# Expert layer: a wide down product summed by VectorE, and image 5's gate logits moved ahead of the tile loop

## What was changed

The down product of a tile becomes two matmuls of 512 columns (the high part of the hidden tile against the high and the low part of w2 side by side) and two of 256 columns (low against high); ScalarE copies the first half of the PSUM bank to SBUF, and VectorE adds the second half to it. Image 5's normalisation and gate logits move from the first steps of the loop to the opening, and the routing steps of group 0 come two steps earlier. In the opening the transposes of image 3 come ahead of the moments products of image 4.

```diff
         BESIDE = (
-            {"normal0": {0: 5}, "normal1": {0: 5}, "logits0": {1: 5}, "logits1": {2: 5},
-             "shift": {3: 2}, "exp": {4: 2}, "choose0": {5: 2}, "choose1": {6: 2}, "choose2": {7: 2}, "choose3": {8: 2},
-             "choose4": {9: 2}, "prefix": {10: 2}, "place0": {11: 2}, "place1": {12: 2},
+            {"shift": {1: 2}, "exp": {2: 2}, "choose0": {3: 2}, "choose1": {4: 2}, "choose2": {5: 2}, "choose3": {6: 2},
+             "choose4": {7: 2}, "prefix": {8: 2}, "place0": {9: 2}, "place1": {10: 2},
              "turn": {1 + i: 16 + i for i in range(8)},
-             "tiles0": {14: 1}, "tiles1": {16: 1}, "tiles2": {18: 1}, "tiles3": {20: 1},
-             "pads0": {17: 1}, "pads1": {19: 1}, "pads2": {21: 1}, "pads3": {23: 1}},
+             "tiles0": {12: 1}, "tiles1": {14: 1}, "tiles2": {16: 1}, "tiles3": {18: 1},
+             "pads0": {15: 1}, "pads1": {17: 1}, "pads2": {19: 1}, "pads3": {21: 1}},
...
-                def y_out(n):
+                def y_first(n):
                     act.wait_ge(sem("down_done"), n + 1)
                     if n >= 3:
                         act.wait_ge(sem(f"y_stored{n % 3}"), 16 * (n // 3))
-                    nc.scalar.activation(y[:, n % 3, :], y_ps(n)[:, 0:C], ACT.Copy).then_inc(sem("y_ready"), 1)
+                    nc.scalar.activation(y[:, n % 3, :], y_ps(n)[:, 0:C], ACT.Copy).then_inc(sem("y_half"), 1)
...
                     if step >= 2:
-                        y_out(step - 2)
+                        y_first(step - 2)
...
+                def y_sum(n):
+                    dve.wait_ge(sem("y_half"), n + 1)
+                    tt(y[:, n % 3, :], y_ps(n)[:, C:2 * C], y[:, n % 3, :], ALU.add).then_inc(sem("y_ready"), 1)
...
                 place1(1)
+                for k in range(KC):
+                    normal(5, k)
                 x_low(0)
...
                         h_low(step - 1)
+                    if step >= 2:
+                        y_sum(step - 2)
                     if step < T:
                         parts(beside(step, NAMES))
...
                     for f in range(KC):
-                        for r, (a, c) in enumerate(PRODUCTS):
-                            ins = nc.tensor.matmul(y_ps(n)[:, 0:C], ht[:, n % 2, c, f, :],
-                                                   w2[:, f, bass.ds(e, 1), a * C:(a + 1) * C].rearrange("p e f -> p (e f)"),
-                                                   start=(f == 0 and r == 0), stop=(f == KC - 1 and r == 2))
+                        nc.tensor.matmul(y_ps(n), ht[:, n % 2, 0, f, :], w2[:, f, bass.ds(e, 1), :].rearrange("p e f -> p (e f)"),
+                                         start=(f == 0), stop=False, skip_group_check=True)
+                    for f in range(KC):
+                        ins = nc.tensor.matmul(y_ps(n)[:, 0:C], ht[:, n % 2, 1, f, :],
+                                               w2[:, f, bass.ds(e, 1), 0:C].rearrange("p e f -> p (e f)"), start=False,
+                                               stop=(f == KC - 1), skip_group_check=True)
                     ins.then_inc(sem("down_done"), 1)
...
                 logits(3, ALL)
+                for q in range(4):
+                    turn(3, q)
                 means(4)
                 variances(4)
-                for q in range(4):
-                    turn(3, q)
                 logits(4, ALL)
                 means(5)
                 variances(5)
                 prefix(1)
+                logits(5, ALL)
                 pe.wait_ge(sem("rows_ready"), 16)
                 pe.wait_ge(sem("slots_ready"), 2)
                 turn_x(0)
```

## What the kernel has to compute

```python
logits = x @ gate_w.T
probs = jax.nn.softmax(logits.astype(jnp.float32), axis=-1)
rw, sel = jax.lax.top_k(probs, TOP_K)            # 2 of 8 experts
rw = rw / jnp.sum(rw, axis=-1, keepdims=True)
combine = jnp.sum(jax.nn.one_hot(sel, E, dtype=x.dtype) * rw[..., None], axis=1)
for e in range(E):
    h = jax.nn.gelu(x @ w1[e].T, approximate=False) * (x @ w3[e].T)
    out = out + combine[:, e:e + 1] * (h @ w2[e].T)
```

## Where the time went without the edit

| | |
|---|---|
| time, median of 3 | 4672.52 us (4653.04 to 4677.3) |
| profiled execution: time / span | 4677.3 us / 4674.4 us |
| busy in the span | PE 3866.6 us (83%), DVE 3227.8 (69%), ACT 1863.2 (40%), POOL 1705.3 (36%) |
| mean granted clock of TensorE | 0.884 of full |
| six 512-column matmuls per tile (L1524) | 243.4 us busy, first start 1393.8, last 1829.8 us |
| six 256-column matmuls per tile (L1544) | 142.3 us busy, first start 1405.3, last 1833.7 us |

### Its profile

One profiled execution on the slowest core, in us unless ns is written; L12 is line 12 of the kernel. 1 busy time (PEld: TensorE's weight loads), 2 busy tenths in 40 slices (PEclk: granted clock), 3 DMA queues, 4 the chain that ended last, 5 costly groups with the idle time before them and its releaser, 6 DMA issues. The chain is left out here.

```text
span 4674.4 us, 76246 instructions
## 1 busy us (share of the span) xinstructions
PE 3866.6 (83%) x27248; PEld 1963.6 (42%) x27296; DVE 3227.8 (69%) x4128; ACT 1863.2 (40%) x3203; POOL 1705.3 (36%) x2099
## 2 busy tenths in 40 slices
PE   2888887888659997499995999999998679858976
PEld 1433433333158885377773233233332423332322
DVE  7677887787765555665672778787887558636754
ACT  1312222222025443100000678787886258516730
POOL 0122221222244345121220556565665336425620
PEclk6889888899659998799997889999999869978977
DMA  0000000000065456323324999999996699579922
GB/s 29 10 27 28 19 18 19 27 27 18 17 209 173 160 181 213 103 91 114 100 97 117 230 218 250 228 229 229 244 241 179 155 216 234 107 122 224 245 93 99
DMA packets 343953, 624.16 MB, mean 134 GB/s; under 512 B 177996, under 2 KB 230028, under 8 KB 337444
## 3 DMA queue, kind: packets, MB, share of 16 engines
q1 hardware_dynamic: 318868, 547.22, 44.7%
q10 hardware_dynamic: 12432, 38.55, 4.4%
q0 software_dynamic: 12288, 33.57, 2.2%
HBM read 463.71 MB, written 155.45 MB: 132 GB/s over the span
## 5 line engine op out<-in xcount | busy, mean ns | idle before, releaser
L2058 POOL TENSOR_SCALAR g_kw<-g_kw 128x512 f32<-128x512 f32 x1536 | 956.7, 647 | 712.7 <-ACT g_kw L2040 653.1
L2040 ACT ACTIVATE g_vw<-ps,l_index 128x512 f32<-128x512 f32 x1536 | 970.6, 685 | 294.4 <-PE ps L2100 294.0
L2077 DVE SCALAR_TENSOR_TENSOR g_prod<-g_vw,ps 128x1024 f32<-128x1024 f32 x768 | 903.2, 1218 | 260.2 <-PE ps L2115 260.0
L2100 PE MATMUL ps<-g_coord,l_spread 80*128 80x512 f32 x1920 | 690.2, 458 | 128.8 <-DMA g_coord<-coords 124.6
L2100 PEld LDWEIGHTS ps<-g_coord,l_spread 80*128 80x128 f32 x1920 | 318.6, 198 | 836.3 <-ACT g_vw L2040 655.2
L1916 PE MATMUL ps<-o_planes,o_w 128*128 128x512 f32 x2304 | 571.2, 410 | 29.8 <-DVE o_planes L1816 16.3
L2115 PE MATMUL ps<-g_kw,g_img 32*32 32x512 f32 x12288 | 474.4, 632 | 58.4 <-DVE g_prod L2077 23.1
L1916 PEld LDWEIGHTS ps<-o_planes,o_w 128*128 128x128 f32 x2304 | 441.6, 192 | 153.4 <-issue 16.4
L2066 DVE TENSOR_SCALAR g_kw<-g_rows,l_index 128x1536 f32<-128x1536 f32 x384 | 390.1, 1016 | 141.0 <-DMA g_rows<-whole 140.9
L2125 PE MATMUL ps<-g_prod,l_fold 128*32 128x512 f32 x3072 | 432.3, 632 | 6.8 <-DVE g_prod L2077 4.7
L750 PE MATMUL ps<-l_rows_p,l_sel 72*128 72x512 bf16 x768 | 274.1, 444 | 176.6 <-DVE l_seen L617 87.8
(11 more groups left out here) (309 smaller groups left out, 4869.5 us busy)
## 6 DMA issues: line engine op xcount, KB each, us to landing
g_rows<-whole SPq DMA_DIRECT2D x1536, 192.0 KB, 12.6
coords<-o_parts SPq DMA_DIRECT2D x32, 1024.0 KB, 4.0
l_x<-xcur SPq DMA_DIRECT2D x24, 1024.0 KB, 7.3
g_coord<-coords ACTq DMA_DIRECT2D x84, 256.0 KB
l_token<-taken SPq DMA_DIRECT2D x149, 128.0 KB
given<-l_y SPq DMA_DIRECT2D x149, 128.0 KB
coords<-o_parts SPq DMA_DIRECT2D x32, 512.0 KB, 5.6
gathered<-g_res SPq DMA_DIRECT2D x48, 256.0 KB, 17.4
```

The costliest lines, as they stand in the source:

```text
L2040: nc.scalar.activation(to, bank(a % RING), ACT.Relu, bias=index[:, 0:1]).then_inc(sem("ring_read"), 1)
L2058: nc.gpsimd.tensor_scalar(part, part, 1.0, 0.0, ALU.min, ALU.max).then_inc(sem("clamped"), 1)
L2077: nc.vector.scalar_tensor_tensor(prod[:, n % PB, 2 * half:2 * half + 2, :].rearrange("p r n -> p (r n)"), vw[:, n % VB, 2 * half:2 * half ...
L2100: nc.tensor.matmul(bank(a % RING), spread[:, h, c if kind == "v" else 4, :], coord[:, s % 2, t, j * HALF:(j + 1) * HALF], start=True, stop ...
```

## Expected

TensorE was taken as the limit of the expert stage, busy 49.19 of 50 us. Matmuls -10, VectorE waits +3, opening net of the loop's return +5: -2 us, forecast 4670 us, range 4654 to 4686.

## On the chip

| | before | after |
|---|---|---|
| time, median of 15 runs | 4669.8 us (4646.07 to 4683.48) | 4696.87 us (4669.21 to 4721.88) |
| profiled execution: time / span | 4677.3 / 4674.4 us | 4685.84 / 4683.9 us |
| mean granted clock, profiled execution | 0.884 | 0.887 |
| first statistics of the expert stage to first up product | 98.7 us | 108.8 us |
| first up product to last down matmul (the loop) | 439.8 us | 443.4 us |

A forecast was written before the change was run, and what follows sets the result against it.

The forecast's parts named there:

- Four matmuls instead of six save 0.07 us per tile, 10 us in all: Down product in the tile loop: two wide and two narrow matmuls take 0.72 us, not 0.79; 10 us over 149 tiles.
- VectorE has room, 3 us of new waits: Expert stage: VectorE gets a 0.42 us sum per tile, crowded only from 1750 to 1800 us; 3 us of TensorE waits allowed.
- The strongest counter-case of the forecast: Loop steps with weighting or normalisation: sum delays gelu product, holding hidden transpose; 0.2 us in 149 steps, 30 us; slower 0.05.
- The opening grows by 12 us and the loop returns 8: Expert stage: work moved to the half-clock opening lengthens it, the loop gets shorter; net about +5 us.
- the earlier transposes of image 3: Opening: image 4's moments product comes behind the four-block transpose, 3.65 us more on the path.
- the logits that left the loop: Loop: it no longer does image 5's logits, a return of about 4 us at full clock.
- the 4 us for an earlier rise of the clock: Loop: the clock should rise earlier against the loop, returning some 4 us.
- Nothing behind the stage changes: Layers behind the expert stage: no change, as the change acts inside that stage alone.

## Looking back

### Why the prediction was wrong

The forecast was 4670 us, at most 4686, and the median of 15 runs is 4696.87 us. The main cause of the slowdown that the traces show is VectorE's new sum of 256 columns per tile. The wide down product that it serves gave TensorE no time, and the sum lengthened the tile loop by 6 to 11 us: with the rest of the change kept, the loop took 432.4 us without the sum, 432.2 with a sum of 8 columns, and 438.3 and 443.4 us (two traces) with the full one. Less TensorE's waits for token tiles, which differ from trace to trace, that is 425.6, 427.3, and 434.3 and 435.6 us: 9 to 10 us for the sum. With the down product and its sum changed alone the loop grew, so counted, by 7 to 8 us. The rest is the opening, the part of the expert stage ahead of the loop: it is 10 us longer, of which the loop returned about 6. The whole stage took 596 to 601 us where the kernel before took 583 to 587. This explains some 13 us of a growth of 27; the rest is the subject of the last point.

- **"Four matmuls instead of six save 0.07 us per tile, 10 us in all": this step failed first.** It set a narrow matmul at 0.13 us by dividing the 0.79 us between the merged rows of the down and the next up product by six. That stretch also holds part of the last transpose: the first of the six starts 0.03 us after it, and the second 0.20 us after the first. The other records give 0.117 us from one 256-column matmul's start to the next's, and 0.231 us for 512 columns. So the price goes by columns here: 6 x 256 before, 2 x 512 + 2 x 256 after, 1536 both times. An undisturbed step took 2.54 us before and 2.53 us after, so the measured saving is 0 to 0.6 us in all. These missing 10 us are the largest error of the sum. The weight loads saved had been hidden already: each is recorded at 0.188 us and they start 0.117 us apart, under the matmuls of the tile. The Trainium skill ("TensorE: Matmul & The Clock Gate", the walk through a matmul under "Step-by-step: what each phase is for") says that TensorE pulls the next weight load ahead while a matmul runs; the trace agrees.
- **"VectorE has room, 3 us of new waits": too small by 3 to 8 us.** It was judged by busy time in stretches of 50 us (27 to 35 of 50). The steps differ within a stretch. In ordinary steps VectorE has more than 0.42 us to spare and the sum is free. In the 11 steps where it also adds two blocks to x, it was full already, and they went from 3.58 to 4.06 us: 5.3 us in all. One step with statistics of a later image went from 3.2 to 4.03 us, another from 3.2 to 3.67, and one with routing from 2.53 to 2.93. The strongest counter-case of the forecast, the late product with gelu holding the hidden transpose, was thus the right mechanism, but mostly in some 15 steps and not 0.2 us in all 149. The Trainium skill ("TensorE: Matmul & The Clock Gate", "Architectural detail: the array is 16× 32×32, not 1× 128×128") calls the queues of ScalarE and VectorE strictly first in, first out. The trace agrees: the product with gelu stands behind the sum, the additions and the weighting, and in a step traced before and after it came 3.69 us after the one before it where it had come 3.10 us after.
- **"The opening grows by 12 us and the loop returns 8": right in kind, both terms some 2 us too large, so that the net came out.** The opening grew by 10 us (98.7 and 97.8 to 108.8 and 108.6). Of this 8.4 us are image 5's normalisation and logits in front of the first token transpose, and 2 us the earlier transposes of image 3, for which 3.65 had been put down: image 4's moments product came 3.4 us later behind image 3's logits, but the wait for VectorE's normalisation behind it was 1.0 us shorter. With only this schedule changed, and the down product as before, the loop took 432.8 us against 439.8 and 437.0, and the stage 589.3 against 586.6 and 582.8: 3 to 7 us net, where +5 was forecast. Of the return 3.8 us are the logits that left the loop, as forecast; the 4 us for an earlier rise of the clock aren't shown. With this schedule TensorE still spent 8.2 us of the loop at half clock, against 11.2 and 8.6 in the traces of before.
- **"Nothing behind the stage changes": held.** Behind the stage the traces of kernels with the full sum show 2780.0, 2790.3 and 2796.9 us, the one with the sum of 8 columns 2796.1, and those without it 2786.7, 2792.5, 2796.4 and 2796.5. These 17 us between single traces don't go with the change.
- **The time.** Summed with the measured terms (opening +10, return -6, sum +8, wide matmuls 0) the forecast would have been +12 us. The medians of 15 runs each differ by 27 us, the means of 12 and 35 runs of a second comparison by 14. At equal granted clock the runs differ by 13, as the stage does in the traces. So about half of the 27 us is the stage. For the other half no trace shows a place. The runs point at the kernel before: the changed kernel has nearly the same mean in both comparisons (4691.1 us in 32 runs, 4692.0 in 12), while the kernel before has 4665.7 in its 15 runs there and 4676.8 in the 48 later ones. A higher clock in those 15 would account for it, but their clocks aren't recorded, and it stays open. The range had its centre at a median of three runs and no allowance for that.

### What to carry to other kernels

Price a matmul from the start of one record to the start of the next, and never from merged rows that overlap their neighbours. Here 256 columns took 0.117 us and 512 columns 0.231, so the price went by columns; the 128-column transposes, 0.108 us apart, were hardly cheaper than 256 columns. Fusing two products that share the stationary operand (the one that is loaded as weights) saved only weight loads, and those were hidden. When work moves to an engine "with room", look at its fullest steps, not at its mean: 0.42 us per tile was free in most of 149 steps and was paid in full in those where VectorE already set the pace. Work moved out of a loop that runs at full clock into an opening at half clock costs twice its time there (7.0 us of logits against 3.8 us).

### What the hardware showed that was not expected

Image 5's and image 4's logits took 7.0 us at a granted clock of 0.50, 1.2 GHz, and the half of image 5's that ran first in the loop before took 1.95 us at 2.4 GHz.

The clock did not rise reliably earlier with the logits ahead of the loop. In the two traces of the whole change it rose to 2.4 GHz 2.6 and 2.5 us after the first up product's start, and TensorE had 6.0 us at half clock in the loop. In the three other traces with the same opening it rose after 4.1 to 4.9 us, and in the three with the old one after 4.4 to 5.2 us. The time at half clock in the loop was 8.2 us with the old down product, 11.7 us without the sum and 7.6 us with a sum of 8 columns, against 11.2, 8.6 and 7.9 us with the old opening. In each of the five traces with the new opening the same 7 us of logits and two token transposes came ahead of the first up product, so what TensorE did just before doesn't tell them apart.
